# Expert items that gather their rows by token number and add their results to residual rows in DRAM

**Trace summary.** One profiled execution on the slowest core, in us unless ns is written; L12 is line 12 of the kernel. 1 busy time (PEld: TensorE's weight loads), 2 busy tenths in 40 slices (PEclk: granted clock), 3 DMA queues, 4 the chain that ended last, 5 costly groups with the idle time before them and its releaser, 6 DMA issues.

```text
span 1161.0 us, 17165 instructions
## 1 busy us (share of the span) xinstructions
PE 949.3 (82%) x5609; PEld 808.5 (70%) x5610; DVE 709.8 (61%) x1326; ACT 460.4 (40%) x785; POOL 325.3 (28%) x157
## 2 busy tenths in 40 slices
PE   3969879999659999957949434599999999999980
PEld 3747778887448677636839321599899999989970
DVE  7882686665855366495583683175366495554482
ACT  2311575542323334113121121265456575555660
POOL 4133100000001244130110035254335364444454
PEclk9979899999778999887969865599879999999995
DMA  7121100000941121121110005567458577656554
GB/s 241 53 73 57 53 0 1 1 1 1 335 175 37 37 73 37 37 73 55 37 55 1 0 1 156 198 210 251 164 168 276 188 257 249 204 197 217 195 181 133
DMA packets 45946, 135.68 MB, mean 117 GB/s; under 512 B 7209, under 2 KB 7590, under 8 KB 45646
## 3 DMA queue, kind: packets, MB, share of 16 engines
q1 hardware_dynamic: 38258, 125.04, 31.6%
q0 software_dynamic: 4480, 5.14, 1.7%
q10 hardware_dynamic: 3164, 4.91, 1.2%
HBM read 113.39 MB, written 21.67 MB: 116 GB/s over the span
## 4 chain that ended last, share of the span: by engine, by line
PE 65%; DVE 16%; issue 9%; POOL 4%; DMA 3%; ACT 2%; DVEq 1%; POOLq 0%; SPq 0%; ACTq 0%
PE bank L666 53%; PE bank L757 7%; DVE BIG L961 2%; POOL wsp L389 2%; POOL BIG L389 2%; DVE stats L968 2%; PE bank L684 1%; DVE Z L1013 1%; DMA U<-in_wmoe 1%; DVE HB L1116 1%; POOL BIG L422 1%; PE bank L890 1%; DVE Z L1017 1%; DMA BIG<-og_rows,slot 1%; DVE X L1340 1%
## 5 line engine op out<-in xcount | busy, mean ns | idle before, releaser
L666 PE MATMUL bank<-BIG 128*128 128x512 f32 (+6 forms) x1503 | 267.2, 336 | 0.0
L666 PEld LDWEIGHTS bank<-BIG 128*128 128x128 f32 (+3 forms) x1503 | 228.6, 193 | 32.6 <-issue 7.3
L385 POOL TENSOR_TENSOR wsp<-raw,wsp 128x1024 fp32r<-128x1024 f32 x36 | 90.7, 2537 | 478.8 <-ACT wsp L437 478.8
L666 PE MATMUL bank<-wsp,BIG 128*125 128x512 f32 (+1 forms) x612 | 157.1, 407 | 3.4 <-DVE BIG L961 3.4
L389 POOL TENSOR_TENSOR wsp<-raw,wsp 128x1024 fp32r<-128x1024 f32 x40 | 96.4, 2414 | 219.8 <-ACT wsp L437 131.4
L666 PEld LDWEIGHTS bank<-BIG,wsp 128*128 128x128 f32 x1080 | 142.7, 208 | 10.3 <-issue 8.3
L666 PE MATMUL bank<-BIG,wsp 128*128 128x256 f32 (+1 forms) x1080 | 142.9, 296 | 7.5 <-issue 7.5
L437 ACT ACTIVATE wsp<-raw 128x1024 fp32r<-128x1024 f32 x112 | 115.1, 1054 | 75.1 <-PE bank L666 74.6
L666 PEld LDWEIGHTS bank<-wsp,BIG 128*125 128x125 f32 (+1 forms) x612 | 113.1, 191 | 36.4 <-issue 11.9
L666 PE MATMUL bank<-wsp,XT 128*125 128x512 f32 x480 | 120.3, 414 | 4.8 <-issue 3.0
L666 PEld LDWEIGHTS bank<-wsp,XT 128*125 128x125 f32 x480 | 94.6, 198 | 30.2 <-issue 4.3
(11 more groups left out here) (204 smaller groups left out, 1030.2 us busy)
## 6 DMA issues: line engine op xcount, KB each, us to landing
raw<-in_wmoe SPq DMA_DIRECT2D x76, 512.0 KB, 4.4
HB<-in_wmoe SPq DMA_DIRECT2D x38, 512.0 KB, 4.4
U<-in_wmoe SPq DMA_DIRECT2D x38, 512.0 KB, 4.4
raw<-in_wstat SPq DMA_DIRECT2D x36, 512.0 KB, 3.4
xg_rows<-BIG SPq DMA_DIRECT2D x1, 6656.0 KB, 23.5
og_rows<-BIG SPq DMA_DIRECT2D x1, 6144.0 KB, 39.4
Z<-xg_rows SPq DMA_DIRECT2D x10, 512.0 KB, 4.3
og_rows<-Z ACTq DMA_DIRECT2D x9, 512.0 KB, 5.3
```

Of the source, the lines that this page charges most:

```text
L385: pool.tensor_tensor(low, raw[:, slot, :], hi.bitcast(F32), ALU.subtract).then_inc(weight_lo, 1)
L666: last = pe.matmul(o_, l, r, start=start and n == 0 and m == 0, stop=stop and n == len(terms) - 1 and m == 2)
```

**Starting point.**

| what | value |
|---|---|
| time, median of 3 runs (lowest to highest) | 1160.54 us (1156.93 to 1161.5) |
| profiled execution: its time / its span | 1162.81 us / 1161.0 us |
| busy: TensorE matmuls, weight loads | 949.3 us (82%), 808.5 us (70%) |
| busy: VectorE, ScalarE, GpSimd | 709.8 us (61%), 460.4 us (40%), 325.3 us (28%) |
| the 6144 KB transfer that fills `og_rows`, issue to landing | 39.4 us |
| one store of an item's result (512 KB), median to landing | 5.3 us |
| one load of an item's rows (512 KB), median to landing | 4.3 us |

**Reference program.**

```python
h = (x - mu) * jax.lax.rsqrt(var + LN_EPS) * ln_g + ln_b
logits = jnp.einsum('btd,ed->bte', h, w_r) + b_r
topk_vals, topk_idx = jax.lax.top_k(logits, K)             # K = 2 of E = 8
gates = jax.nn.softmax(topk_vals, axis=-1)
hf = h.reshape(B * T, d)                                   # 625 x 512
hid = jax.nn.gelu(jnp.einsum('nd,edf->nef', hf, W1) + b1, approximate=False)   # 2048 wide
expert_stack = jnp.einsum('nef,efd->ned', hid, W2) + b2
gathered = jnp.take_along_axis(expert_stack, idx_flat[:, :, None], axis=1)
mixed = jnp.sum(gathered * gates_flat[:, :, None], axis=1)
return x + mixed
```

**Modification.** Rows with their gates are stored by token number into `z_rows`, and the residual into `acc_rows`. For every item, VectorE makes a one-hot of slots (125 x 256 in 5 tiles), TensorE multiplies it by the column of token numbers, and the 256 numbers that result steer a gather of the item's rows and, one item later, an accumulating scatter of its gated results into `acc_rows`. Slots that hold no token read row 0 and add into spare rows. The gates are applied by ScalarE as it evicts the results. At the end `acc_rows` is copied to the output by one transfer. The filling of `xg_rows` and `og_rows`, the scatters ahead of the items, and the gathers and sums behind them are gone.

```diff
-        gsl = sb("gsl", [TP, NT, 2])
-        slot = sb("slot", [TP, NT, 2], I32)
-
-        xg_rows = nc.dram_tensor("xg_rows", ((NI + 1) * SLOTS, D), F32, kind="Internal").ap()
-        og_rows = nc.dram_tensor("og_rows", (NI * SLOTS, D), F32, kind="Internal").ap()
+        dump = sb("dump", [128, 2])
+        gid = sb("gid", [128, 2], I32)
+        oid_next = sb("oid_next", [128, 2], I32)
+        oid = sb("oid", [128, 2], I32)
+        off = sb("off", [128, 2])
+        gsel = sb("gsel", [128, 2])
+        late = tot[:, :, :].rearrange("p a n -> p (a n)")
+        OH = late[:, 0:NT * SLOTS].bitcast(F16).rearrange("p (a n) -> p a n", a=NT)
+        iota_h = late[:, 1280:1536].bitcast(F16)
+        token = late[:, 1536:1536 + NT].bitcast(F16)
+        dense = late[:, 1544:1624].bitcast(F32).rearrange("p (a n) -> p a n", a=NT)
+        srel = late[:, 1624:1634].bitcast(F32)
+        slot1 = late[:, 1634:1634 + 2 * NI + 2].bitcast(F32)
+
+        z_rows = nc.dram_tensor("z_rows", (N + 1, ZW), F32, kind="Internal").ap()
+        acc_rows = nc.dram_tensor("acc_rows", (DUMP + SLOTS, D), F32, kind="Internal").ap()
 
         def flat(t):
             return t[:, :, :].rearrange("p a b -> p (a b)")
...
                     sp.wait_ge(rows_free, 1)
                     rows_load(0, 6, 6, rows_in_s[1])
                     sp.dma_start(b2f, b2_0).then_inc(b2_in, 16)
-                    sp.wait_ge(blank_ready, 1)
-                    for to, sem_ in ((xg_rows, xg_blank), (og_rows, og_in)):
-                        sp.dma_start(to.rearrange("(t p) n -> p t n", p=128),
-                                     blank.unsqueeze(1).to_broadcast([128, to.shape[0] // 128, D])
-                                     ).then_inc(sem_, 16)
+                    sp.wait_ge(rows_in_s[1], 16)
+                    sp.dma_start(acc_rows[DUMP:DUMP + SLOTS, :].rearrange("(h p) n -> p h n", p=128),
+                                 rows_all[:, 0:2, :]).then_inc(acc_fill, 16)
+                    sp.dma_start(acc_rows[0:1, :], rows_all[0:1, 0, :]).then_inc(acc_fill, 16)
+                    sp.dma_start(z_rows[0:1, 0:D], rows_all[0:1, 0, :]).then_inc(acc_fill, 16)
+                    sp.dma_start(z_rows[0:1, D:ZW], rows_all[0:1, 0, 0:NX]).then_inc(acc_fill, 16)
                 if n >= RING:
                     sp.wait_ge(weight_lo, n - RING + 1)
                 sp.dma_start(raw[:, n % RING, :], wstat[n]).then_inc(raw_in[n % RING], 16)
...
                     rows_load(3, 3, 3, self_rows_in)
 
             sp.wait_ge(rows_free, 2)
+            sp.wait_ge(acc_fill, 64)
             rows_load(0, 12, 6, rows_in_s[2])
             for k in range(RING):
                 sp.wait_ge(weight_lo, STATIC - RING + k + 1)
                 sp.dma_start(raw_slot(k), wmoe[0, k]).then_inc(item_raw[k], 16)
             sp.wait_ge(rows_free, 3)
             rows_load(0, 18, 2, rows_in_s[3])
+            z_by_token = z_rows[1:N + 1, :].rearrange("(p j) n -> p j n", p=TP)
+            acc_by_token = acc_rows[1:N + 1, :].rearrange("(p j) n -> p j n", p=TP)
+            for j in range(NT):
+                sp.wait_ge(xs_src, 2 * NT + j + 1)
+                for p0, p1 in PSPLIT:
+                    sp.dma_start(z_by_token[p0:p1, j, 0:D], Z[p0:p1, j, :]).then_inc(z_out, 16)
+            sp.wait_ge(gates2_ready, 1)
+            for p0, p1 in PSPLIT:
+                sp.dma_start(z_by_token[p0:p1, :, D:ZW], gat[p0:p1, :, 0, :]).then_inc(z_out, 16)
             sp.wait_ge(items_ready, 1)
             for k in range(RING, DEEP):
                 if k == RING + 2:
                     sp.wait_ge(acc_full, ACC["FB"] + NT)
                 sp.dma_start(raw_slot(k), wmoe[0, k]).then_inc(item_raw[k], 16)
-
-            def item_rows(i):
-                return xg_rows[bass.ds(i * SLOTS, SLOTS), :].rearrange("(h p) n -> p h n", p=128)
-
-            sp.wait_ge(xg_sent, 32 * NT)
-            sp.dma_start(xg, item_rows(0)).then_inc(xg_in, 16)
+            sp.wait_ge(acc_drained, ACC["END"])
+            for p0, p1 in PSPLIT:
+                sp.dma_start(acc_by_token[p0:p1, :, :], X[p0:p1, :, :]).then_inc(acc_init, 16)
             n_items = sp.value_load(items[0:1, NI + 1:NI + 2], min_val=1, max_val=NI)
             with sp.Fori(0, n_items) as i:
                 here = sp.value_load(items[0:1, bass.ds(i, 1)], min_val=0, max_val=NX - 1)
...
                     sp.dma_start(raw_slot(k),
                                  wmoe[bass.ds(here if k < PER_ITEM else after, 1), k % PER_ITEM]
                                  .rearrange("a p n -> (a p) n")).then_inc(item_raw[k % DEEP], 16)
-                    if m == DEEP:
-                        sp.wait_ge(xt_full, i * 2 + 2)
-                        sp.dma_start(xg, item_rows(i + 1)).then_inc(xg_in, 16)
-            for j in range(NT):
-                sp.wait_ge(x_done, j + 1)
-                sp.dma_start(out[:, j, :], X[:, j, :]).then_inc(out_done, 16)
-            sp.wait_ge(out_done, 16 * NT)
+            sp.wait_ge(og_in, n_items * 32 + 32)
+            sp.nop().then_inc(og_all, 1)
+            sp.wait_ge(og_all, 1)
+            sp.dma_start(out.rearrange("p j n -> (p j n)").rearrange("(a b) -> a b", a=320),
+                         acc_rows[1:N + 1, :].rearrange("t n -> (t n)").rearrange("(a b) -> a b", a=320)
+                         ).then_inc(out_done, 16)
+            sp.wait_ge(out_done, 16)
 
 
...
+            pool.wait_ge(at_lo, NT)
+            io(iota_h, [[1, SLOTS]], 0)
+            pool.iota(slot1, [[SLOTS, NI + 1]], base=1, channel_multiplier=0,
+                      allow_small_or_imprecise_dtypes=True).then_inc(iotas, 1)
+            pool.iota(token, [[1, NT]], base=1, channel_multiplier=NT,
+                      allow_small_or_imprecise_dtypes=True).then_inc(iotas, 1)
             pool.wait_ge(xs_src, 3 * NT)
             for k in range(RING):
                 item_lo(0, k)
-            pool.wait_ge(slots_ready, 1)
-            pool.wait_ge(xg_blank, 16)
-            for c in range(2):
-                for j in range(NT):
-                    pool.indirect_dma_start(xg_rows, bass.IndirectOffsetOnAxis(ap=slot[:, j, c:c + 1], axis=0),
-                                            Z[0:TP, j, :], None).then_inc(xg_sent, 16)
+
+            def fetch_rows():
+
+                for h in range(2):
+                    pool.indirect_dma_start(xg[:, h, :], None, z_rows,
+                                            bass.IndirectOffsetOnAxis(ap=gid[:, h:h + 1], axis=0)).then_inc(xg_in, 16)
+
+            pool.wait_ge(acc_fill, 64)
+            pool.wait_ge(z_out, 32 * (NT + 1))
+            pool.wait_ge(gid_ready, 1)
+            fetch_rows()
             for k in range(RING, DEEP):
                 item_lo(0, k)
+
+            def add_rows(src):
+
+                for h in range(2):
+                    pool.indirect_dma_start(acc_rows, bass.IndirectOffsetOnAxis(ap=oid[:, h:h + 1], axis=0),
+                                            src[:, h, :], None, compute_op=ALU.add).then_inc(og_in, 16)
+
+            pool.wait_ge(oid_set, 1)
+            add_rows(rows_all)
+            pool.wait_ge(acc_init, 32)
             pool.wait_ge(items_ready, 1)
             n_items = pool.value_load(items[0:1, NI + 1:NI + 2], min_val=1, max_val=NI)
             with pool.Fori(0, n_items) as i:
                 for m in range(0, PER_ITEM, 2):
+                    if m == 8:
+                        pool.wait_ge(gid_ready, i + 2)
+                    if m == PER_ITEM - 2:
+                        pool.wait_ge(ys_done, i + 2)
                     item_lo(i, m + DEEP)
-            pool.wait_ge(og_in, n_items * 16 + 16)
-            pool.nop().then_inc(og_all, 1)
-            pool.wait_ge(og_all, 1)
-            for j in range(NT):
-                for c in range(2):
-                    pool.indirect_dma_start(GO[:, c, j, :], None, og_rows,
-                                            bass.IndirectOffsetOnAxis(ap=slot[:, j, c:c + 1], axis=0)
-                                            ).then_inc(go_in[j], 16)
+                    if m == 8:
+                        fetch_rows()
+                add_rows(ysf)
 
 
         @block.scalar
...
                     else:
                         act.wait_ge(o_used, i * 8 + (q + 1))
                     if m == PER_ITEM - 1:
-                        act.wait_ge(og_in, i * 16 + 16)
-                        act.activation(ysf[:, 0, :], ps[0][:, :], ACT.Copy)
-                        copy(ysf[:, 1, :], ps[1][:, :], ys_done)
+                        act.wait_ge(og_in, i * 32 + 32)
+                        act.wait_ge(gate_sel, i + 1)
+                        act.activation(ysf[:, 0, :], ps[0][:, :], ACT.Copy, scale=gsel[:, 0:1])
+                        act.activation(ysf[:, 1, :], ps[1][:, :], ACT.Copy, scale=gsel[:, 1:2]).then_inc(ys_done, 1)
                     hi_item(i, m + DEEP)
                     if (kind, q) == ("h", 7):
                         gathered(i * 2 + 2)
```

(114 more changed lines are left out.)

**After the run.** The edit cost 4.6% of the run time.

The changed kernel takes 1214.19 us (median of 4 runs, 1208.11 to 1215.72); the kernel before, with a fourth run beside it, takes 1160.07 us. The ratio is 1.046, with a 95% interval of 1.042 to 1.050: slower by about 54 us. The profiled execution took 1208.11 us, with a span of 1206.1 us, 45.1 us more than the span before.

A forecast was written before the change was run, and what follows sets the result against it. TensorE, busy for all 42 us of an item window, was taken to bound the items. From 1160.5 us, minus 15 ahead, minus 14 at the end, plus 10 for matmuls and 5 for waits, gave 1146 us, range 1128 to 1170.

The forecast's parts named there:

- what is added inside the items: Inside the nine items: ten one-column matmuls per item cost 10 us, TensorE's waits for one-hots and next rows 5 us.
- Ahead of the items: Before the first item: two gathers replace ten scatters and a read back, first transposes at 718 us, 15 us gained.
- Behind the items: After the last matmul: eviction, subtraction, two accumulating scatters, their landing and a copy take 20 us instead of 34, 14 gained.
- The added matmuls: Inside each item on TensorE: ten one-column matmuls cost 1.2 us per item, 10 us over nine items.
- I allow 0.6 us per item: Inside each item: TensorE may wait for one-hots after the first output unit and for next rows, 5 us in all.
- have room: Inside the items, window 873 to 915 us: VectorE busy 25.5 and GpSimd 19.8 of 42 us, so both can take work.
- the way to be slower: Mid-item: accumulating transfers land late, VectorE waits, next rows come late, TensorE idles 4 us more per item: 1182 us; slower 0.19.
- the prediction's sentence on the added work: Inside the items: the next rows' fetch sits behind a GpSimd subtraction and two issues; within the 0.6 us per item allowed.

**Why the prediction was wrong.**

The prediction was 1146 us, faster; the measured time is 1214 us, slower. Two of its three parts, ahead of the items and behind them, held; the third, what is added inside the items, failed by 64 us.

- **Ahead of the items**, it saw 15 us gained from two gathers in the place of ten scatters and a read back. The first transposes moved from 733.1 to 715.7 us: 17.4 us. Right.
- **Behind the items**, it saw 14 us gained. From the last matmul to the end the time went from 34.0 to 17.7 us: 16.3 us. Right, though not in each term: the two scatters took 4.0 us to issue, not 3, and the copy landed in 5.5 us, not 8.
- **The added matmuls** were put at 1.2 us per item, from fifteen small ones that took 1.76 us. Ten of them take 0.43 us in an item, so this term was too large by a factor of three, and it is not where the time went.
- **The step that failed** is "I allow 0.6 us per item" for the waits on the one-hots and the next rows, 5 us over nine items. By the trace, 33.9 us of waiting for the one-hots (in seven items) and 16.7 us for the rows (in seven items) were recorded. The allowance rested on the busy shares, by which VectorE and GpSimd "have room", but VectorE was held up by GpSimd at one place of an item, which a share of busy time does not show. The clock had no term at all: after one such stand it was 0.56 over 5.6 us, near the lower of its two levels, before it was full again. All in all the items take 78.9 us longer, where the prediction allowed 15.

The main cause of the measured slowdown is that TensorE stands in mid-item for the one-hots of the next item's slots. With only the slot-number matmuls two units later in TensorE's program the kernel took 1173 us instead of 1214. With that and the gathers of the next rows issued ahead of one GpSimd subtraction it took 1152 us, level with the kernel before (1157.7 us in the same series, ratio 0.9935): undoing the two waits is worth 62 us, more than the whole slowdown of 54.

Why the one-hots are late is shown by experiment too. The change puts GpSimd's wait for the evicted result ahead of one of its weight subtractions, and two scatters (2.41 and 1.57 us) behind it, so that GpSimd starts the next item behind and runs two subtractions back to back. With only that weight subtraction moved ahead of the wait, the kernel took 1185 us in its one run, and VectorE's subtractions at the raw buffers a mean of 1.89 us instead of 2.80. While the pair runs, VectorE stands: a subtraction that takes 1.22 us undisturbed takes 6.16. When the one-hots were made ahead of that subtraction, they took 6.90 us instead of 1.07, and the kernel 1193 us; when GpSimd's two subtractions were cut to an eighth of their columns, with nothing else changed, VectorE's subtractions fell from a mean of 2.80 to 1.82 us (1.79 in the kernel before), the recorded wait for the one-hots from 33.9 to 3.5 us, and the kernel took 1164 us (1157 us for the kernel before on that chip).

The Trainium skill has the rule in "SBUF — State Buffer", section "Who interferes with whom": the pair of ports that VectorE and GpSimd share is an exclusive lock, and a VectorE instruction with two inputs in SBUF contends over it with a GpSimd instruction that reads SBUF. This case's trace agrees, with 6.16 us for VectorE's subtraction of two SBUF tensors around GpSimd's 5.29.

The prediction named the way to be slower, TensorE idle 4 us more in each of nine items, but put it on accumulating transfers that land late. TensorE did stand, some 6 us more per item, but not for that: the transfers landed in a median of 6.7 us, no wait of VectorE for them is recorded, and the kernel with the two waits removed and the same transfers ran in 1152 us. That its 4 us an item are near to this is luck. The rows were late because of where GpSimd issues their gather, as the prediction's sentence on the added work said; it was the size that was off, 16.7 us recorded and 21 us gained when the gathers went earlier.

How much is standing and how much the clock can be read from the traces, though no run separated them. Of the 78.9 us, 54 are idle time of TensorE (61.1 us over the items, 7.5 before). The other 25 are longer busy time (411.6 us, 386.4 before), of which the new matmuls make about 4 (9 x 0.43). The remaining 21 go with the granted clock: without the new matmuls, busy time times mean granted clock is 359 us in both kernels (386.4 x 0.93 and 407.7 x 0.88), an estimate from these four numbers.

What stays open: in the kernel of 1152 us, traced in a run of 1160.59 us, the items still take 426.0 us, 32 more than in the kernel before. TensorE idles 10 us more than before (17.5 in all) and is busy 22 us longer, 4 of which are the new matmuls and the rest goes with the mean granted clock of 0.89; why the clock stays lower there was not tested. Nor was it tested what VectorE's subtractions at the raw buffers, which keep a mean of 2.77 us there, still cost.

**What to carry to other kernels.**

A small product that waits for another engine belongs in the busy engine's program behind the work that does not wait, as far as its consumer allows: the ten matmuls cost 0.43 us, and moving them two units later was worth 41 us. Busy shares do not tell whether an engine has room: VectorE was busy for 25.5 of 42 us before the change, yet it could not deliver in the 6 us in which GpSimd caught up. When work is added to GpSimd, look at which of its later instructions it pushes together, and what VectorE has to do at that time.

**What the runs showed of the hardware.**

- VectorE got no turn between two GpSimd subtractions that ran back to back: its 1.22 us instruction, begun 0.22 us behind the first, ended 1.1 us behind the second (6.16 us around their 5.29). With five short instructions of one tensor input each in that place, the group took 6.90 us instead of 1.07.
- In the 5.5 to 5.9 us behind each of the seven stands of TensorE for the one-hots, of 4.3 to 6.1 us, the granted clock was 0.50 to 0.72 with TensorE busy throughout.
- Accumulating scatters into DRAM of 128 rows of 2 KB landed in 4.9 to 7.8 us, a median of 6.7, in the items of the changed kernel, where the plain store of twice the size took a median of 5.3 us before. Each took GpSimd 1.56 to 2.43 us to issue.
- A copy of 1250 KB inside DRAM landed in 5.5 us, 233 GB/s (1250 x 1024 bytes / 5.5 us), where the 6144 KB store of the kernel before made 160 GB/s (6144 x 1024 bytes / 39.4 us).
